# A gather engine relieved column by column: two columns copied by ScalarE, one by VectorE, through registers loaded from finished 16-bit addresses

## The chip, the cores and the metric

The kernel runs on one core of a Trainium2 chip. The metric is the device time of one execution in microseconds. Before the change the median of three runs is 7898.7 us (7895.71 to 7898.76). The five engines are called here as the profile calls them: PE is TensorE, DVE is VectorE, ACT is ScalarE, POOL is GpSimd, SP is SyncE, which only issues transfers. A trailing q (ACTq, SPq, POOLq) means the sequencer of that engine, which reads the instructions, works on registers and hands work to the engine.

## The reference

A graph network of two layers on 12,500 nodes of 96 features and 400,000 edges of 32 features, all float32. The edges are sorted by their destination `dst`; `src` is random.

```python
h = relu(layernorm(x))                      # per node, over 96 features
def conv(X, W_msg, W_edge, W_root, b):
    msg = X[src] @ W_msg + edge_attr @ W_edge          # one row of 96 per edge
    agg = segment_max(msg, dst)                        # empty segments give 0
    return agg + X @ W_root + b
c1 = leaky_relu(conv(h, ...)); c2 = leaky_relu(conv(c1, ...))
return x + c2
```

## The kernel before, in words

**Nodes.** A first pass (`norm`) normalizes the nodes, turns them so that the features lie on 96 partitions (`feat_t`, 96 x 12,500, which stays in SBUF), multiplies them with `W_msg` and stores the products as a table of rows in HBM (`msg_table`). A middle pass (`mid`) does the same for the second layer, and a last pass (`fin`) adds the input and stores the result.

**Edges.** Each partition owns 3125 consecutive edges, worked on in 125 chunks of 25 columns: a column is one edge for each of the 128 partitions. Per chunk and layer:

- SP loads the indices `ids`, one column of `src` onto a single partition (`picks`), and the edge features `attr`, and stores finished rows `run` (`ids_loads`, `attr_loads`, `edge_store`).
- POOL gathers 24 of the 25 columns, one indirect DMA each: 128 rows of `msg_table` into `rows` (L386).
- The 25th column is not gathered. ACT takes it from `feat_t`: for each of its 128 edges, it copies one column of 96 features into `pick_t` (L705), and PE multiplies the 128 columns with `W_msg` (L548). The position of each copy is read at run time: a TENSOR_LOAD (L702) reads 32 node numbers from `picks` into 32 registers of ACTq, and ahead of each copy one register operation (L704) turns the node number into an address. A chunk has four such loads, two before ACT's copies of `pen` and `attr_t` (L721 to L727) and two behind them.
- PE turns `attr` (L520), in layer 0 builds a histogram of the destinations from one-hot tiles (L507), and then for each group of four columns adds up edge product (L540) and gathered rows (L543) in a PSUM bank. It waits for all 24 gathers of the chunk first.
- DVE runs the segmented maximum column by column (L958: a new row is the maximum of the message and the row before plus a penalty), and in layer 0 makes the one-hot tiles (L935, L938) and adds the histogram (L964).

Chunk buffers form a ring of three (`RING`): what loads, gathers or picks for chunk k waits until the messages of chunk k-3 are made (`msg_ready`). The order on each engine is written out by hand; semaphores alone connect the engines. A Fori loop holds three chunks in its body.

Of the kernel before, what the change touches and what calls it, by code (L numbers as in the profile page):

```python
# [20 lines left out]

# [6 lines left out]
F32 = mybir.dt.float32  # L28
BF16 = mybir.dt.bfloat16
I32 = mybir.dt.int32  # L30
ACT = mybir.ActivationFunctionType
# [31 lines left out]
PICKED = 1  # L63
TG = T - PICKED
BATCH = 32
# [18 lines left out]

def freed_columns(g):
# [7 lines left out]
assert P * EPP == E and CHUNKS * T == EPP and LEFT > 0 and len(BANK_OF) == NQ and T % 4 == 1 and P % BATCH == 0  # L93


def build(nc, x, src, dst, edge_attr, w_msg, w_edge, w_root, bias, out):
    with ExitStack() as ctx:  # L97
# [12 lines left out]

        msg_table = [nc.dram_tensor(f"msg_table{l}", (N, D), F32).ap() for l in range(2)]
# [9 lines left out]
        src_columns = src.rearrange("(p k t) -> k t p", p=P, t=T)  # L121
# [4 lines left out]

        ident = sb("ident", [P, P])
# [19 lines left out]
        x_in = rows[0:NP, :, :].rearrange("p c n -> p (c n)")[:, 0:NR * GT * D].rearrange("p (b n) -> p b n", b=NR)  # L147
        node_in = sb("node_in", [P, NR, GT * D])
        msg_out = sb("msg_out", [NP, NR, GT * D])

        feat_t = sb("feat_t", [D + 1, N])
        feat_by_tile = feat_t[:, :].rearrange("d (p n) -> d n p", n=NODES)
        picks = sb("picks", [1, RING, PICKED * P], I32)
        pick_t = sb("pick_t", [D, RING, PICKED * P])
# [42 lines left out]
        ones_made = sem("ones_made")  # L197
        hot_made, hist_done, hist_added = sem("hot_made"), sem("hist_done"), sem("hist_added")
# [17 lines left out]
        class EdgePhase:  # L216

            def __init__(s, name):
                s.attr_loaded, s.ids_loaded = sems(name + "_attr_loaded", RING), sems(name + "_ids_loaded", RING)
                s.picks_loaded, s.picked = sems(name + "_picks_loaded", RING), sem(name + "_picked")  # L220
# [17 lines left out]

        def gathered_by(ph, last, c, t):


            return ph.last_gathered[t // 4] if last and c == LAST else ph.gathered[c]
# [10 lines left out]
        edges = [EdgePhase("edge0"), EdgePhase("edge1")]  # L253
# [5 lines left out]
        def _(sp):  # L259
# [16 lines left out]
            def ids_loads(ph, i, c):  # L276

                k = RING * i + c
                wait_slot(sp, ph.gathered[c], 16 * TG * i)
                sp.dma_start(ids[:, c, :], src_chunks[:, k, :]).then_inc(ph.ids_loaded[c], 16)  # L280

                wait_slot(sp, ph.picked, k - RING + 1)
                with nc.allow_non_contiguous_dma(reason="one column of src on one partition"):
# [45 lines left out]
            with sp.Fori(1, NSTEPS) as it:  # L329
                norm_loads(it)  # L330
            for c in range(RING):
# [13 lines left out]
        def _(pool):  # L345
# [28 lines left out]
            def gather_edges(ph, table, tables_stored):  # L374
# [4 lines left out]
                def step(i, slots=RING, last=False):  # L379
                    for c in range(slots):  # L380
# [4 lines left out]
                        for t in range(TG):  # L385
# [40 lines left out]

            gather_edges(edges[0], msg_table[0], norm.stored)
# [8 lines left out]
        def _(pe):  # L436
# [74 lines left out]
            def edge_pass(ph, layer):  # L511
                def step(i, slots=RING, last=False):
                    for c in range(slots):
                        k = RING * i + c

                        pe.wait_ge(ph.attr_loaded[c], 16 * (i + 1))
                        wait_slot(pe, ph.copied, 3 * k)
                        for g, (t, n) in enumerate(QUADS):
                            into = turn_a if g < 4 else turn_b
                            tr = pe.transpose(into[0:n * DE, (g % 4) * P:(g % 4 + 1) * P],  # L520
                                              attr[:, c, t * DE:(t + n) * DE], ident[:, :])
                            if g in (3, NQ - 1):
                                tr.then_inc(ph.turned, 1)
# [4 lines left out]
                        one_by_one = last and c == LAST  # L528
                        if not one_by_one:
                            pe.wait_ge(ph.gathered[c], 16 * TG * (i + 1))  # L530
                        for g, (t, n) in enumerate(QUADS):
                            if one_by_one and layer == 0 and g == HISTOGRAM_LAST:
                                histogram(k)
                            rest = max(0, min(n, TG - t))
# [7 lines left out]
                            if rest:  # L542
                                mm = pe.matmul(to[:, 0:rest * D], ident[:, :], rows[:, c, t * D:(t + rest) * D],  # L543
                                               start=False, stop=True)
                            for u in range(max(t, TG), t + n):
                                if u == TG:
                                    pe.wait_ge(ph.picked, k + 1)
                                mm = pe.matmul(to[:, (u - t) * D:(u - t + 1) * D],  # L548
                                               pick_t[:, c, (u - TG) * P:(u - TG + 1) * P], w_msgs[layer][:, :],
                                               start=False, stop=True)  # L550
                            mm.then_inc(ph.msg_ready, 1)

                step(0)
# [41 lines left out]
        def _(act):  # L595
            act.dma_start(w_msgs[0][:, :], w_msg[0]).then_inc(w_loaded, 16)

# [98 lines left out]

            ids_of = [act.alloc_register(f"pick{n}") for n in range(BATCH)]

            def pick(ph, c, first, last):

                for at in range(first, last, BATCH):
                    act.load(ids_of, picks[0:1, c, at:at + BATCH])  # L702
                    for n in range(BATCH):
                        node = act.snap(ids_of[n], min_val=0, max_val=N - 1)  # L704
                        ins = act.copy(pick_t[:, c, at + n:at + n + 1], feat_t[0:D, bass.ds(node, 1)])  # L705
                return ins

# [323 lines left out]
```

## Time and profile before

| | us |
|---|---|
| median of 3 runs | 7898.7 |
| the profiled execution, its own time | 7905.36 |
| its span, first to last instruction | 7903.6 |
| POOL busy | 5913.8 (75%) |
| ACT busy | 3685.2 (47%) |
| PE busy | 3542.4 (45%) |
| DVE busy | 2892.3 (37%) |

How to read it: the span is one execution's, on the slowest (here the only) core. Busy time leaves out register work, waits and the issuing of DMAs by sequencers, so an engine whose sequencer is at work can be counted as idle; the profile then names "issue" as what ended the idle time. Instructions of one engine overlap: ACT's small copies last 191 ns each and begin more closely than that. The layer 0 edge pass takes the stretch from about 81 to 3843 us, layer 1 that from about 4000 to 7751 us.

### The profile page before, as it was taken

The page shows a single profiled execution, that of the slowest core. Times are in us where ns is not written, and L with a number is a line of the kernel's source. Part 1 is how long each engine was busy: PE and PEld are TensorE (multiplying, and loading weights), DVE is VectorE, ACT ScalarE, POOL GpSimd, SP SyncE. Part 2 cuts the span into 40 slices and gives each one's busy share as a digit, 9 for nine tenths or more (in the row PEclk, how much of TensorE's full clock was granted, in tenths as well). Part 3 has the DMA queues.
Part 4 walks back from the last instruction along what each step waited for, and adds up shares of the span by engine and source line. Part 5 has one row for each costly group of instructions (what it writes and reads, how often), then busy time and mean ns, then how long its engine had stood idle before and what let it go on. Part 6 is the DMA issues. An engine that isn't in the chain of part 4 may idle for free. (4 is left out here: it accounts for less than half of the span.)

```text
span 7903.6 us, 123956 instructions
## 1 busy us (share of the span) xinstructions
PE 3542.4 (45%) x12882; PEld 2268.6 (29%) x12882; DVE 2892.3 (37%) x7095; ACT 3685.2 (47%) x33142; POOL 5913.8 (75%) x6254
## 2 busy tenths in 40 slices
PE   5454444544445444444644344343433434343343
PEld 4333333333333333333532222222222222222223
DVE  5544444444444444444322222222222222222222
ACT  4444444444444444444344444444444444444441
POOL 6777777777777777777777777777777777777776
PEclk9666666666666666666666666666666666666665
DMA  3333333333333333333323333333333333333333
GB/s 106 96 99 92 97 93 97 96 94 98 93 97 92 97 99 93 97 92 97 85 81 97 92 98 92 96 92 97 99 92 96 92 97 96 93 98 92 96 90 103
DMA packets 359316, 750.36 MB, mean 95 GB/s; under 512 B 182440, under 2 KB 195196, under 8 KB 326716
## 3 DMA queue, kind: packets, MB, share of 16 engines
q0 software_dynamic: 198528, 305.34, 17.6%
q1 hardware_dynamic: 150448, 422.60, 15.3%
q10 hardware_dynamic: 9612, 16.35, 0.7%
q14 instruction: 714, 5.85, 0.2%
q8 instruction: 14, 0.23, 0.0%
HBM read 422.02 MB, written 321.80 MB: 94 GB/s over the span
## 5 line engine op out<-in xcount | busy, mean ns | idle before, releaser
L386 POOL DMA_INDIRECT rows<-msg_table,ids x6000 | 5686.0, 948 | 1855.4 <-issue 1842.0
L705 ACT COPY pick_t<-feat_t 96x1 f32 x32000 | 3310.9, 191 | 2171.5 <-issue 2171.5
L958 DVE SCALAR_TENSOR_TENSOR run<-run,pen,bank 128x96 f32<-128x96 f32 x6250 | 1968.2, 315 | 4737.7 <-PE bank L543 4383.5
L540 PE MATMUL bank<-w_blocks,attr_t 128*128 128x384 f32 (+1 forms) x3500 | 1691.8, 571 | 3305.0 <-DMA rows<-msg_table,ids 3223.3
L540 PEld LDWEIGHTS bank<-w_blocks,attr_t 128*128 128x128 f32 (+1 forms) x3500 | 768.9, 234 | 3950.3 <-issue 3522.6
L543 PE MATMUL bank<-rows,ident 128*128 128x384 f32 x3000 | 1457.9, 573 | 0.0
L724 ACT COPY attr_t<-turn_a 128x512 f32<-128x512 f32 x250 | 146.5, 586 | 1724.6 <-PE turn_a L520 1724.6
L543 PEld LDWEIGHTS bank<-rows,ident 128*128 128x128 f32 x3000 | 695.7, 232 | 556.6 <-issue 286.2
L507 PE MATMUL spare_bank<-hot 128*125 128x100 bf16 x3125 | 362.8, 308 | 885.2 <-DVE hot L938 885.2
L507 PEld LDWEIGHTS spare_bank<-hot 128*125 128x125 bf16 x3125 | 342.6, 228 | 921.1 <-DVE hot L938 920.7
L935 DVE TENSOR_TENSOR hot<-iota_bank,node_p 128x3125 bf16<-128x3125 f32 x125 | 426.6, 3413 | 10.4 <-issue 10.3
L938 DVE TENSOR_TENSOR hot<-iota_bank,node_j 128x2500 bf16<-128x2500 f32 x125 | 344.0, 2752 | 0.0
L418 POOL DMA_INDIRECT node_in<-run_rows,end_ids x200 | 193.5, 968 | 65.9 <-issue 54.3
L520 PE MATMUL turn_a<-ident,attr 128*128 128x128 f32 x1000 | 151.6, 273 | 1.1 <-ACT msg_out L648 0.7
L473 PE MATMUL bank<-w_root,feat_t 97*125 97x96 f32 x400 | 100.3, 436 | 78.4 <-DVE node_in L837 78.4
L520 PE MATMUL turn_b<-ident,attr 128*128 128x128 f32 x750 | 123.4, 274 | 0.0
L520 PEld LDWEIGHTS turn_a<-ident,attr 128*128 128x128 f32 x1000 | 118.8, 148 | 1.6 <-ACT msg_out L648 0.9
L473 PEld LDWEIGHTS bank<-w_root,feat_t 97*125 97x125 f32 x400 | 95.2, 325 | 82.8 <-DVE node_in L837 82.7
L548 PE MATMUL bank<-w_msg,pick_t 96*128 96x96 f32 x500 | 115.4, 312 | 0.0
L462 PE MATMUL bank<-w_msg,feat_t 96*125 96x96 f32 x400 | 98.8, 433 | 1.4 <-ACT feat_t L638 1.4
L837 DVE TENSOR_TENSOR node_in<-node_in,bank 125x480 f32<-125x480 f32 x40 | 26.2, 654 | 199.1 <-DMA node_in<-run_rows,end_ids 199.1
L462 PEld LDWEIGHTS bank<-w_msg,feat_t 96*125 96x125 f32 x400 | 95.6, 326 | 2.6 <-issue 2.1
(96 smaller groups left out, 751.2 us busy)
## 6 DMA issues: line engine op xcount, KB each, us to landing
run_rows<-run SPq DMA_DIRECT2D x248, 1200.0 KB, 4.5
attr<-in_edge_attr SPq DMA_DIRECT2D x250, 400.0 KB, 3.3
rows<-msg_table,ids POOLq DMA_INDIRECT x6000, 2.5
msg_table<-msg_out ACTq DMA_DIRECT2D x40, 234.4 KB
out<-msg_out ACTq DMA_DIRECT2D x20, 234.4 KB
rows<-in_x SPq DMA_DIRECT2D x20, 210.0 KB
msg_out<-in_x SPq DMA_DIRECT2D x20, 210.0 KB
ids<-in_src SPq DMA_DIRECT2D x250, 12.5 KB, 1.7
```

The lines of the kernel that those rows point to most:

```text
L386: pool.indirect_dma_start(out=rows[:, c, t * D:(t + 1) * D], out_offset=None, in_=table, in_offset=bass.IndirectOffsetOnAxis(ap=ids[:, c, ...
L418: pool.indirect_dma_start(out=node_in[:, b, j * D:(j + 1) * D], out_offset=None, in_=run_rows, in_offset=bass.IndirectOffsetOnAxis(ap=end_ ...
L462: mm = pe.matmul(bank[b % 2][0:NP, j * D:(j + 1) * D], feat_by_tile[0:D, GT * q + j, :], w_msgs[layer][:, :], start=True, stop=True)
L473: mm = pe.matmul(to[0:NP, j * D:(j + 1) * D], feat_by_tile[:, GT * q + j, :], w_roots[layer][:, :], start=True, stop=True)
L507: mm = pe.matmul(spare_bank[0:NP, 0:NODES], hot_p[:, t, :], hot_j[:, t, :], start=(t == 0), stop=(t == T - 1))
L520: tr = pe.transpose(into[0:n * DE, (g % 4) * P:(g % 4 + 1) * P], attr[:, c, t * DE:(t + n) * DE], ident[:, :])
L540: pe.matmul(to, attr_t[0:n * DE, c, g * P:(g + 1) * P], w_blocks[layer][0:n * DE, 0:n * D], start=True, stop=False)
L543: mm = pe.matmul(to[:, 0:rest * D], ident[:, :], rows[:, c, t * D:(t + rest) * D], start=False, stop=True)
L705: ins = act.copy(pick_t[:, c, at + n:at + n + 1], feat_t[0:D, bass.ds(node, 1)])
L935: dve.tensor_tensor(hot_p, iota_bank[:, 0:NP].unsqueeze(1).to_broadcast([P, T, NP]), node_p[:, bass.ds(T * k, T)].unsqueeze(2).to_broadcas ...
L938: dve.tensor_tensor(hot_j, iota_bank[:, 0:NODES].unsqueeze(1).to_broadcast([P, T, NODES]), node_j[:, bass.ds(T * k, T)].unsqueeze(2).to_br ...
L958: dve.scalar_tensor_tensor(out=run[:, c, t * D:(t + 1) * D], in0=was, scalar=pen[:, c, t:t + 1], in1=bank[BANK_OF[g]][:, s * D:(s + 1) * D ...
```

## The change

For each chunk POOL gathers 22 columns in place of 24; in the third slot of the ring, in layer 0 only, 23 (`POOL_COLUMNS`, which the diff prints). Columns 23 and 24 are copied by ACT, column 22 by DVE, with the same one-column copies from `feat_t`.

DVE computes once, at the start, the finished byte address (`4 * src + start of feat_t`) of each edge in columns 21 to 24 as 16-bit numbers, which SP stores to HBM as `pick_table`. For each chunk SP loads the addresses of four columns onto one partition. A TENSOR_LOAD now reads 16 addresses of 16 bits, and 16 copies follow with no register operation between them. `feat_t` moves to the lowest addresses so that 16 bits reach it. ACT turns `attr_t` out for chunk k+1 after the picks of chunk k, and PE turns `attr` one chunk ahead. The scratch of the dynamic DMAs shrinks to 8192 bytes.

```diff
+POOL_COLUMNS = [[22, 22, 23], [22, 22, 22]]
+WORDS = 2
+FROM = T - 2 * WORDS
+DVE_WORD, ACT_WORD = range(WORDS)
+SCRATCH = 8192
...
+def halves(tg, word):
+    return [h for h in range(2) if FROM + 2 * word + h >= tg]
...
+        def pick(engine, copy, c, word, which, size):
+            def loaded(h, at):
+                addresses = [engine.alloc_register(f"address{next(serial)}") for _ in range(size)]
+                engine.load(addresses, picks_by_column[0:1, c, 2 * word + h, at:at + size])
+                return [engine.snap(a, donate=True, min_val=feat_at, max_val=feat_at + 4 * (N - 1),
+                                    guaranteed_mod_val=0, out_of_modulus=4) for a in addresses]
+            batches = [(h, at) for h in which for at in range(0, P, size)]
+            ready = loaded(*batches[0])
+            for b, (h, at) in enumerate(batches):
+                for n, address in enumerate(ready):
+                    to = (2 * word + h) * P + at + n
+                    ins = copy(pick_t[:, c, to:to + 1], feat_bytes[:, bass.ds(address - feat_at, 4)].bitcast(F32))
+                if b + 1 < len(batches):
+                    ready = loaded(*batches[b + 1])
...
@@ SP, one transfer of picks per chunk
-                    sp.dma_start(picks[:, c, :].rearrange("o (a p) -> o a p", p=P),
-                                 src_columns[bass.ds(k, 1), TG:T, :]).then_inc(ph.picks_loaded[c], 16)
+                    sp.dma_start(picks[:, c, :].rearrange("o (t p) -> o t p", t=2 * WORDS),
+                                 pick_table[:, bass.ds(2 * WORDS * k, 2 * WORDS)].rearrange("p t -> t p")).then_inc(ph.picks_loaded[c], 16)
...
@@ POOL
-                        for t in range(TG):
+                        for t in range(ph.tg[c]):
                             pool.indirect_dma_start(
...
@@ PE, per chunk
+                        if not (last and c == LAST):
+                            turn_attr(*((i, c + 1) if c + 1 < RING else (i + 1, 0)))
...
+                                if u == max(tg, FROM + 2 * ACT_WORD):
+                                    pe.wait_ge(ph.picked_by_act, turns(ph.by_act, i, c))
+                                if u == tg and ph.by_dve[c]:
+                                    pe.wait_ge(ph.picked_by_dve, turns(ph.by_dve, i, c))
...
@@ ACT, per chunk: pen, then the picks, then attr_out of the next chunk
-                        pick(ph, c, 0, PICKED * P // 2)
+                        if ph.by_act[c]:
+                            wait_slot(act, ph.msg_ready, NQ * (k - RING + 1))
+                            act.wait_ge(ph.picks_loaded[c], 16 * (i + 1))
+                            apart(act)
+                            pick(act, act.copy, c, ACT_WORD, halves(ph.tg[c], ACT_WORD), 16).then_inc(ph.picked_by_act, 1)
+                        if not (last and c == LAST):
+                            attr_out(k + 1, (c + 1) % RING)
...
@@ DVE, at the start and per chunk
+                dve.tensor_scalar(pick_addresses[:, :].rearrange("p (k t) -> p k t", t=2 * WORDS),
+                                  src_i.rearrange("p (k t) -> p k t", t=T)[:, :, FROM:T], 4.0, float(feat_at),
+                                  ALU.mult, ALU.add).then_inc(addresses_made, 1)
...
+                            if t == 0 and ph.by_dve[c]:
+                                dve.wait_ge(ph.picks_loaded[c], 16 * (i + 1))
+                                apart(dve)
+                                which = halves(ph.tg[c], DVE_WORD)
+                                pick(dve, dve.tensor_copy, c, DVE_WORD, which, 16).then_inc(ph.picked_by_dve, 1)
```

How the instructions stand on ACT, in the loop body of layer 0 before: the end of a run of picks, the copies of `pen` and `attr_t`, and the start of the next run (an ISA row of L704 is the register operation, L702 the load of 32 registers).

```order
1028 L705 COPY pick_t<-feat_t 96x1
1029 L82 REGISTER_ALU
1030 L721 ISA
1031 L721 COPY pen<-penalty 128x25
1032 L723 ISA
1033 L724 COPY attr_t<-turn_a 128x512
1034 L725 REGISTER_ALU
1035 L726 COPY attr_t<-turn_b 128x256
1036 L727 COPY attr_t<-turn_b 32x128
1037 L702 TENSOR_LOAD picks
1038 L704 ISA
1039 L705 COPY pick_t<-feat_t 96x1
```

The same place on ACT after the change (L277 is the load of 16 registers, L286 the copy).

```order
251 L277 TENSOR_LOAD picks
252 L286 COPY pick_t<-feat_t 96x1 x16
253 L277 TENSOR_LOAD picks
254 L286 COPY pick_t<-feat_t 96x1 x16
255 L88 ISA
256 L772 ISA
257 L773 COPY attr_t<-turn_a 128x512
258 L774 REGISTER_ALU
259 L775 COPY attr_t<-turn_b 128x256
260 L776 COPY attr_t<-turn_b 32x128
```

The register operation ahead of each copy is gone, loads stand every 16 copies in place of every 32, and the copies of `attr_t` come behind all 16 batches of the chunk before.

DVE in the loop body of layer 0 before: the two one-hot tiles, and at once the columns of the segmented maximum.

```order
118 L935 TENSOR_TENSOR hot<-iota_bank,node_p 128x3125
119 L938 REGISTER_ALU
120 L938 TENSOR_TENSOR hot<-iota_bank,node_j 128x2500
121 L955 ISA
122 L958 SCALAR_TENSOR_TENSOR run<-run,pen,bank 128x96
```

The same place on DVE after the change; eight pairs of load and 16 copies stand there, of which the first two and the last are shown.

```order
151 L1006 TENSOR_TENSOR hot<-iota_bank,node_p 128x3125
152 L1009 REGISTER_ALU
153 L1009 TENSOR_TENSOR hot<-iota_bank,node_j 128x2500
154 L1027 ISA
155 L277 TENSOR_LOAD picks
156 L286 COPY pick_t<-feat_t 96x1 x16
157 L277 TENSOR_LOAD picks
158 L286 COPY pick_t<-feat_t 96x1 x16
...
170 L286 COPY pick_t<-feat_t 96x1 x16
171 L1032 ISA
172 L1035 SCALAR_TENSOR_TENSOR run<-run,pen,bank 128x96
```

The picks stand between the one-hot tiles and the segmented maximum of the same chunk, ahead of DVE's wait for the messages.

## Rows read from the trace of the kernel before

**Rows 1.** The waits: who waited for whom, us in total, times, longest.

```profile
DVE run L958 <- PE bank L543: 4383.5, 501, 44.5
...
PE bank L540 <- DMA rows<-msg_table,ids: 3223.3, 248, 34.5
```

**Rows 2.** Groups of instructions: xcount | busy us, mean ns | idle before, releaser.

```profile
L386 POOL DMA_INDIRECT rows<-msg_table,ids x6000 | 5686.0, 948 | 1855.4 <-issue 1842.0 <-DMA msg_table<-msg_out 13.5
...
L958 DVE SCALAR_TENSOR_TENSOR run<-run,pen,bank 128x96 f32<-128x96 f32 x6250 | 1968.2, 315 | 4737.7 <-PE bank L543 4383.5 <-ACT pen L721 147.7 <-DVE run L958 0.7
```

**Rows 3.** POOL alone in two stretches: length, busy (count), clock, DMA share, GB/s.

```profile
1000.00:3000.00 2000.00, 1512.44 (x1600) 0.67 0.34 95
5000.00:7000.00 2000.00, 1512.50 (x1600) 0.67 0.34 95
```

**Rows 4.** ACTq's register loads of L702: count, duration min/median/max in ns.

```profile
L702 ACTq TENSOR_LOAD <-picks x1000: 1938/1961/3443, 93.6 to 7740.6; - x167
```

**Rows 5.** ACTq's register operations of L704, the same columns.

```profile
L704 ACTq FUSED_REGOPS  x32000: 44/44/56, 95.8 to 7745.6; - x199
```

**Rows 6.** ACT in order of time, one chunk (start, us, what, idle before).

```profile
1035.21 0.59 ACT L724 COPY attr_t<-turn_a 128x512 f32<-128x512 f32 x1 [6.20 <-PE turn_a L520]
1035.69 0.38 ACT L726 COPY attr_t<-turn_b 128x256 f32<-128x256 f32 x1
1035.95 0.25 ACT L727 COPY attr_t<-turn_b 32x128 f32<-32x128 f32 x1
1037.78 3.27 ACT L705 COPY pick_t<-feat_t 96x1 f32 x32 [1.57 <-issue]
1042.94 2.18 ACT L705 COPY pick_t<-feat_t 96x1 f32 x21 [1.89 <-issue]
```

**Rows 7.** ACT in order of time, the rest of that chunk.

```profile
1048.56 3.27 ACT L705 COPY pick_t<-feat_t 96x1 f32 x32 [2.08 <-issue]
...
1057.20 0.21 ACT L721 COPY pen<-penalty 128x25 f32 x1
```

**Rows 8.** DVE in order of time, one chunk of layer 0 and the next's one-hot tiles.

```profile
1087.73 1.36 DVE L958 SCALAR_TENSOR_TENSOR run<-run,pen,bank 128x96 f32<-128x96 f32 x4 [14.90 <-PE bank L543]
1089.75 7.31 DVE L958 SCALAR_TENSOR_TENSOR run<-run,pen,bank 128x96 f32<-128x96 f32 x21 [0.65 <-PE bank L543]
...
1097.49 3.42 DVE L935 TENSOR_TENSOR hot<-iota_bank,node_p 128x3125 bf16<-128x3125 f32 x1 [0.25 <-issue]
1100.82 2.75 DVE L938 TENSOR_TENSOR hot<-iota_bank,node_j 128x2500 bf16<-128x2500 f32 x1
```

**Rows 9.** DVE in order of time, one chunk of layer 1.

```profile
5025.28 1.37 DVE L958 SCALAR_TENSOR_TENSOR run<-run,pen,bank 128x96 f32<-128x96 f32 x4 [20.33 <-PE bank L543]
5027.84 7.33 DVE L958 SCALAR_TENSOR_TENSOR run<-run,pen,bank 128x96 f32<-128x96 f32 x21 [1.19 <-PE bank L543]
```

**Rows 10.** Both in order of time: gathers beside DVE's preparations.

```profile
105.74 3.41 DVE L895 SCALAR_TENSOR_TENSOR node_j<-run 128x3125 bf16<-128x3125 f32 x1
106.95 3.02 POOL L386 DMA_INDIRECT rows<-msg_table,ids  x1 [0.30 <-issue]
...
109.26 0.15 DVE L903 TENSOR_TENSOR seam<-edge_f 128x1 f32<-128x1 f32 x1
109.32 0.15 DVE L904 TENSOR_TENSOR seam<-edge_f 128x1 f32<-128x1 f32 x1
109.39 0.15 DVE L905 TENSOR_TENSOR seam<-edge_f 128x1 f32<-128x1 f32 x1
...
110.28 0.95 POOL L386 DMA_INDIRECT rows<-msg_table,ids  x1 [0.30 <-issue]
...
110.80 0.15 DVE L915 CAST seam_ids<-seam 128x1 int32<-128x1 f32 x1
```

**Rows 11.** SPq's transfers of picks: issues and time to landing.

```profile
L284 SPq DMA_DIRECT2D picks<-in_src x250: 512/539/627, 56.8 to 7663.6; - x125
...
DMA to landing us min/median/max: 2.1/2.1/3.4
```

More of the change, by code:

```diff
@@ L82, in wait_slot, with turns @@
         engine.wait_ge(semaphore, count)
+def halves(tg, word):
+    return [h for h in range(2) if FROM + 2 * word + h >= tg]
+def turns(columns, i, c):
+    each = [int(n > 0) for n in columns]
+    return sum(each) * i + sum(each[:c + 1])
 def freed_columns(g):
@@ L278, in ids_loads @@
                 k = RING * i + c
-                wait_slot(sp, ph.gathered[c], 16 * TG * i)
+                wait_slot(sp, ph.gathered[c], 16 * ph.tg[c] * i)
                 sp.dma_start(ids[:, c, :], src_chunks[:, k, :]).then_inc(ph.ids_loaded[c], 16)
-                wait_slot(sp, ph.picked, k - RING + 1)
-                with nc.allow_non_contiguous_dma(reason="one column of src on one partition"):
-                    sp.dma_start(picks[:, c, :].rearrange("o (a p) -> o a p", p=P),
-                                 src_columns[bass.ds(k, 1), TG:T, :]).then_inc(ph.picks_loaded[c], 16)
+                if ph.by_act[c]:
+                    wait_slot(sp, ph.picked_by_act, turns(ph.by_act, i - 1, c))
+                    apart(sp)
+                if ph.by_dve[c]:
+                    wait_slot(sp, ph.picked_by_dve, turns(ph.by_dve, i - 1, c))
+                    apart(sp)
+                with nc.allow_non_contiguous_dma(reason="the addresses of a column onto one partition"):
+                    sp.dma_start(picks[:, c, :].rearrange("o (t p) -> o t p", t=2 * WORDS),
+                                 pick_table[:, bass.ds(2 * WORDS * k, 2 * WORDS)].rearrange("p t -> t p")).then_inc(ph.picks_loaded[c], 16)
             def attr_loads(ph, i, c):
@@ L511, in edge_pass, with turn_attr @@
             def edge_pass(ph, layer):
+                def turn_attr(i, c):
+                    k = RING * i + c
+                    pe.wait_ge(ph.attr_loaded[c], 16 * (i + 1))
+                    wait_slot(pe, ph.copied, 3 * k)
+                    for g, (t, n) in enumerate(QUADS):
+                        into = turn_a if g < 4 else turn_b
+                        tr = pe.transpose(into[0:n * DE, (g % 4) * P:(g % 4 + 1) * P],
+                                          attr[:, c, t * DE:(t + n) * DE], ident[:, :])
+                        if g in (3, NQ - 1):
+                            tr.then_inc(ph.turned, 1)
                 def step(i, slots=RING, last=False):
@@ L533, in step @@
                                 histogram(k)
[L534 removed]
+                            rest = max(0, min(n, tg - t))
                             if one_by_one and rest:
@@ L695, in fin_pass @@
                     step(it)
[L697 to L706, printed above, removed]
@@ L708, in edge_pass, with attr_out, step @@
-            def edge_pass(ph, turned, setup=None):
-                def step(i, slots=RING):
+            def edge_pass(ph, turned, setup=None):
+                def attr_out(k, c):
+                    wait_slot(act, ph.msg_ready, NQ * (k - RING + 1))
+                    act.wait_ge(ph.turned, 2 * k + 1)
+                    act.copy(attr_t[:, c, 0:4 * P], turn_a[:, 0:4 * P]).then_inc(ph.copied, 1)
+                    act.wait_ge(ph.turned, 2 * k + 2)
+                    act.copy(attr_t[:, c, 4 * P:(NQ - 1) * P], turn_b[:, 0:(NQ - 5) * P]).then_inc(ph.copied, 1)
+                    act.copy(attr_t[0:DE, c, (NQ - 1) * P:NQ * P], turn_b[0:DE, (NQ - 5) * P:(NQ - 4) * P]
+                             ).then_inc(ph.copied, 1)
+                def step(i, slots=RING, last=False):
@@ L710, in step @@
                     for c in range(slots):
                         k = RING * i + c
-                        wait_slot(act, ph.msg_ready, NQ * (k - RING + 1))
-                        act.wait_ge(ph.picks_loaded[c], 16 * (i + 1))
-                        apart(act)
-                        pick(ph, c, 0, PICKED * P // 2)
-                        if setup is not None and isinstance(k, int) and k == 0:
-                            setup()
                         wait_slot(act, ph.columns, T * (k - RING + 1))
@@ L731, in edge_pass @@
                 act.wait_ge(turned, NT * NG)
+                if setup is not None:
+                    setup()
+                attr_out(0, 0)
                 step(0)
@@ L734, in edge_pass @@
                     step(i)
-                step(FULL, LEFT)
+                step(FULL, LEFT, last=True)
             norm_pass()
@@ L965, in step @@
                                               ).then_inc(hist_added, 1)
+                dve.wait_ge((norm if layer == 0 else mid).copied, NT * NG)
                 step(0)
```

74 lines of the change are left out of this document (40 added, 34 removed).

## The prediction

> **What bounds the kernel now.** I read the waits first. DVE waits 4383.5 us for PE's messages and PE waits 3223.3 us for gathered rows [rows 1]; both end at POOL, so the question is whether POOL itself ever waits. The groups by line answer it: 6000 gathers are busy for 5686.0 us, and 1842.0 us of the idle time before them is "issue", time in which POOL waited for nothing that the trace shows [rows 2]. Two stretches of 2000 us, one in each layer, hold 1600 gathers each [rows 3], that is 1.250 us per gather without exception: 24 gathers are a chunk's 30.0 us. The other engines follow this beat.
>
> Per chunk, the others have this much to do. DVE in layer 0: from the first column at 1087.73 to the end of the next chunk's one-hot tiles at 1103.57, 15.8 us [rows 8]; in layer 1 from 5025.28 to 5035.17, 9.9 us, gaps that wait for PE included [rows 9]. ACT: from the `attr_t` copy at 1035.21 to the end of the `pen` copy at 1057.41, 22.2 us [rows 6, 7], of which I have to know what each part costs, since ACT gets a second column.
>
> **ACT's copies, taken apart.** A run of 32 copies takes 3.27 us, so one begins every (3.27 - 0.19) / 31 = 99 ns, with 1.89 to 2.08 us of idle time ahead of a run [rows 6, 7]. The register operation of each copy takes 44 ns on ACTq [rows 5]; 55 ns are left for the copy itself. The load of 32 registers takes 1.961 us there [rows 4], 61 ns per register or 15.3 ns per byte, and explains the idle 1.89. Can the load hide? The idle time behind the three `attr_t` copies is 1.57 us instead of 1.89 [rows 6]: this load began while ACT still worked on what had been handed over. So the sequencer runs ahead of the engine, if the engine is the slower one; before the change it was not, since 99 ns of sequencer work lie behind each copy.
>
> How fast ACT itself can follow: the `attr_t` copies last 0.59 and 0.38 us, and the next begins 0.48 and 0.26 us after each [rows 6], 0.11 us before their end. A copy of 0.19 us may then begin every 0.08 to 0.09 us; I take 0.09.
>
> **The change part by part.**
>
> POOL. Layer 0 has 42 + 42 chunks of 22 gathers and 41 of 23 = 2791, layer 1 has 125 x 22 = 2750; together 5541, 459 fewer. At 1.250 us, -574 us. A chunk becomes 27.5 us (28.75 for one with 23).
>
> ACT. A chunk has 16 batches of 16 copies. Sequencer per batch: 16 x 0.055 = 0.88 us, the load, and some 0.03 to start. The load of 16 registers of 16 bits is in no row. Bounds from the row of 32 registers of 32 bits: a quarter by bytes, 0.49 us; half by registers, 0.98 us; all of it, 1.96 us, if the cost is fixed; nothing below 0.49 has a reason. I take 0.6, near the byte end, because it reads contiguous bytes of one partition, and keep the rest for the rivals. Batch: 0.88 + 0.6 + 0.03 = 1.51 us against 16 x 0.09 = 1.44 us for the engine: the sequencer is the slower, and nothing is exposed beyond it. 16 x 1.51 = 24.2, and 1.2 us for `pen` and `attr_t` (0.48 + 0.26 + 0.25 + 0.21 [rows 6, 7]) make 25.4 us. That is 2.1 us under POOL's 27.5. ACT remains hidden for any load up to (27.5 - 1.2) / 16 - 0.91 = 0.73 us.
>
> The Trainium skill gives two figures here. Its page "DMA: Bandwidth & Descriptors" (Latency and other measured facts) puts a floor of about 600 ns under a tensor_load; read as the whole price it gives the 25.4 us above, read as a fixed part (0.6 plus a quarter of the remaining 1.36, 0.94 us) it gives 16 x 1.85 + 1.2 = 30.8 us and is the second rival. The trace can't tell, since it has loads of one size only. Its page "ScalarE: Activation LUTs" (What ACT_TABLE_LOAD costs) says that back-to-back ACTIVATEs overlap by about 93 ns; by that a copy begins every 98 ns, the chunk is 26.3 us, and the margin halves. The overlap of 0.11 us in the rows is a little larger than the page's.
>
> DVE. The picks of one column are 8 batches. Small instructions on DVE begin 0.065 us apart (109.26 to 109.39 for two steps [rows 10]); 16 x 0.065 + 0.6 + 0.03 = 1.67, times 8 = 13.4 us. Layer 0: 15.8 + 13.4 = 29.2 us in two chunks of three, 15.8 in the third, a mean of 24.7 against POOL's 27.9. Layer 1: 9.9 + 13.4 = 23.3 against 27.5. Even with a load of 0.98 us the means are 26.7 and 26.3. So DVE falls behind by under 2 us in two chunks and recovers in the third; POOL does not feel it, because a gather waits only for the messages of three chunks earlier, some two chunks (55 us) of slack. PE, which waits for picks only ahead of its sixth group of columns, starts its first four groups while DVE picks, into four banks.
>
> PE. One matmul per group of gathered rows becomes shorter or goes, two of pick columns come on; with 3223 us of waiting [rows 1] this costs nothing. Turning `attr` a chunk ahead matters only so that ACT finds it ready: PE turns chunk k+1 at once after chunk k-1, and ACT gets there 25 us later.
>
> Transfers. Picks now move 512 numbers of 2 bytes instead of 128 of 4. A landing takes 2.1 us [rows 11]; four times that, 8.4 us, is the upper bound, and hidden by the same two chunks. SP's queue holds ids, picks, attr and the store of one chunk; the wait for DVE's picks of chunk k-3 stands ahead of the attr transfer, and that chunk is long done. The load of all of `src` at the start (1.6 MB beside the first node loads) and the address table cost between 0 and 5 us; the first gather waits for the stored table of the first pass anyway. I take 2.
>
> Ends of the layers. In the last chunk of a layer the picks must be done when the last gather lands. DVE begins them when chunk 124's predecessor is through and may be 3 us late; two layers, +6 us with the bounds 0 and 15.
>
> **Sum.** 7905.4 (the profiled execution) - 574 + 2 + 6 = 7339 us. That execution was 6.7 us above the median of the runs, so 7333 us for the median.
>
> **Rivals.**
>
> 1. ACT becomes the bound, mildly. Loads of 0.73 to 0.88 us, or an engine that can't begin copies faster than the 99 ns seen plus some exposed load. For it: the margin is 2.1 us of 27.5, the load was never measured in this form, and the middle of its bounds, 0.74, is just at the limit. Against: the load hides behind queued copies in the row that shows it. Price: ACT's chunk less 27.6, times 250; a typical 28.5 us gives +225, 7560 us.
>
> 2. ACT becomes the bound, and the kernel slower. Place: ACTq, the load of each batch. If 16 registers cost half of 32 whatever their width, 0.98 us, the batch is 0.88 + 0.98 + 0.03 = 1.89 us and the chunk 31.4 us, 1.4 more than before: 7899 + 250 x 1.4 + 8 = 8257 us. It decides from 30.0 us per chunk on, that is a load above 0.89 us. For it: 61 ns per register is what a register-by-register read would show. Against it: the row is as well met by 15.3 ns per byte.
>
> 3. DVE's copies hold POOL back. While DVE worked on the whole width with two inputs in SBUF until 109.15, a gather lasted 3.02 us instead of 0.95 [rows 10]. If each one-column copy did this, POOL would lose up to 128 x 0.065 = 8.3 us in each of the 84 + 125 chunks with DVE picks: 7333 + 209 x 8.3 = 9070 us; with a tenth of that 7510 us. Against: the gather at 110.28 lasted 0.95 us while DVE worked on one-column tiles, one of them the one-input CAST at 110.80 [rows 10]. The Trainium skill's page "SBUF — State Buffer" (section "SBUF: two separate sides") calls this the "DVE blocks DMA" trap and names the fp32 `tensor_copy` from SBUF to SBUF, which is this copy; that rule is why the rival has a chance at all.
>
> That the change does not do what it says I leave out: the compiled order has no register operation between the copies on either engine.
>
> **How the numbers follow.** Forecast (POOL still the bound) 0.75; rival 1 0.11; rival 2 0.09; rival 3 0.04; anything else 0.01. The likeliest case alone spans 7315 (no cost at the start and the ends, layers that end a little sooner) to 7360. The range of 8 in 10 takes in this case and the nearer half of rival 1: 7300 to 7560. About 0.2% (16 us) is what a measurement of this kernel can tell from no change. Faster: 0.75 + 0.11 + a small part of rival 3 = 0.88. Slower: rival 2 and most of rival 3, 0.11. Same: 0.01.
>
> **What the changed profile would show.** If I am right: 5541 gathers, still about 0.947 us long with "issue" as the only idle time ahead of them, and 800 gathers per 1000 us; TENSOR_LOADs on ACTq of 0.5 to 0.7 us; ACT's copies beginning less than 95 ns apart on average over a batch with its load; ACT waiting for PE's turned `attr` once per chunk by some 2 us. Rival 1 or 2: that wait is gone, POOL has waits for PE's messages, and the loads last 0.75 us or more. Rival 3: gathers with a median above 0.95 us in chunks with DVE picks, and layer 0's third chunk free of it. The forecast fails if the load of 16 is much above 0.73 us, or if ACT can't take a one-column copy every 0.1 us.

## The result and the profile after

| | before | after |
|---|---|---|
| median of the runs, us | 7898.65 (4 runs, 7895.71 to 7898.76) | 18105.84 (4 runs, 18101.3 to 18110.75) |
| ratio after/before | | 2.2925, 95% interval [2.2885, 2.2965] |
| span of the profiled execution, us | 7903.6 | 18106.8 |
| gathers of POOL in 2000 us of layer 0 and of layer 1 | 1600, 1600 | 625 (1000:3000), 616 (11000:13000) |
| register load of the picks on ACTq, median | 1961 ns, 32 registers | 3372 ns, 16 registers |

The forecast was 7333 us, 7.2% faster. The kernel is 129% slower.

The waits of the changed kernel (who <- whom: us in total, times, longest) answer to [rows 1]:

```profile
ACT pick_t L286 <- issue: 10900.8, 3994, 10.8
POOL rows L446 <- PE bank L617: 10316.2, 239, 46.4
...
DVE run L1035 <- PE bank L617: 6433.5, 250, 50.7
PE bank L617 <- ACT pick_t L286: 6405.4, 250, 50.7
```

Read them as a chain, from the end to the source. POOL, whose idle time before was all but 13.5 us "issue" [rows 2], now waits for PE 239 times, about once per chunk, up to 46.4 us. PE's L617 is the matmul of the picked columns, and it waits for ACT's copies, 250 times. ACT's copies wait for "issue": for nothing that the trace shows of other engines, so the time is their own sequencer's. The page's chain that ended last says the same in shares:

```profile
issue 57%; ACT 34%; ACTq 6%; POOL 1%; PE 1%; DMA 0%; DVE 0%; POOLq 0%; SPq 0%; DVEq 0%
```

What the sequencer does in that time is in the view of the load's line (count, then duration min/median/max in ns), which answers to [rows 4]:

```profile
L277 ACTq TENSOR_LOAD <-picks x4000: 3357/3372/10762, 131.5 to 17950.7; - x191
L277 DVEq TENSOR_LOAD <-picks x1672: 3580/3586/10379, 132.3 to 17922.3; - x186
```

Half as many registers, a quarter of the bytes, and 1.7 times the time. ACT in order of time, one chunk in layer 0 (start, us, what, idle before), answers to [rows 6, 7]:

```profile
5006.96 0.21 ACT L784 COPY pen<-penalty 128x25 f32 x1 [1.17 <-DVE run L1035]
5016.75 1.58 ACT L286 COPY pick_t<-feat_t 96x1 f32 x16 [9.58 <-issue]
5020.67 1.58 ACT L286 COPY pick_t<-feat_t 96x1 f32 x16 [2.34 <-issue]
...
5075.73 1.58 ACT L286 COPY pick_t<-feat_t 96x1 f32 x16 [2.31 <-issue]
5077.22 0.57 ACT L773 COPY attr_t<-turn_a 128x512 f32<-128x512 f32 x1
...
5078.12 0.21 ACT L784 COPY pen<-penalty 128x25 f32 x1
```

A chunk lasts from 5006.96 to 5078.12, 71.2 us: 16 batches, one every 3.91 us, are 62.6; the first batch waits 7.2 us longer than the others; the copies of `attr_t` and `pen` are the rest. Over 116 chunks of each layer the copies of `pen` follow each other at 70.8 us on average: 250 x 70.8 = 17700 us, and the 400 us left are as many as the kernel before spends outside its chunks (7904 - 250 x 30.0).

POOL's and DVE's own work is what it was: the gathers, 459 fewer, take 946 ns as in [rows 2], beside DVE's copies too, as the timeline shows.

```profile
L446 POOL DMA_INDIRECT rows<-msg_table,ids x5541 | 5243.6, 946 | 12141.9 <-PE bank L617 10316.2
```

```profile
5025.32 0.94 POOL L446 DMA_INDIRECT rows<-msg_table,ids  x1 [0.30 <-issue]
...
5025.88 0.38 DVE L286 COPY pick_t<-feat_t 96x1 f32 x5
```

DVE has the same trouble, hidden behind ACT's: its batches of one column begin 4.11 us apart.

```profile
5037.91 1.06 DVE L286 COPY pick_t<-feat_t 96x1 f32 x16 [3.05 <-issue]
5042.02 1.06 DVE L286 COPY pick_t<-feat_t 96x1 f32 x16 [3.05 <-issue]
```

The page's DMA issues (KB each, us to landing) show a second thing. Before, these transfers landed after 4.5, 3.3 and 1.7 us:

```profile
run_rows<-run SPq DMA_DIRECT2D x248, 1200.0 KB, 9.9
attr<-in_edge_attr SPq DMA_DIRECT2D x250, 400.0 KB, 8.2
...
ids<-in_src SPq DMA_DIRECT2D x250, 12.5 KB, 10.2
```

Two questions follow. Why does a load of 16 registers take 3.37 us: the 16-bit form, the count, the alignment, or what runs beside it? And why is a load at the start of each chunk slower still? In the chunk above it is the first, which alone lasts 9.49 us.

### The profile page after: what moved, and what is told of

Read it like the earlier page. It is cut to its first block, busy times and chain, and to the rows that moved or that the text cites. A ratio compares the mean times of both kernels' runs of the same rounds, so it can differ in the third digit from the quotient of the medians.

```text
span 18106.8 us, 157714 instructions
## 1 busy us (share of the span) xinstructions
PE 4186.1 (23%) x13800; PEld 2813.8 (16%) x13800; DVE 4655.2 (26%) x33848; ACT 6685.0 (37%) x65142; POOL 5474.1 (30%) x5795
## 4 chain that ended last, share of the span: by engine, by line
issue 57%; ACT 34%; ACTq 6%; POOL 1%; PE 1%; DMA 0%; DVE 0%; POOLq 0%; SPq 0%; DVEq 0%
ACT pick_t L286 33%; ACTq L277 6%; POOL node_in L478 1%; ACT attr_t L773 1%; ACT attr_t L775 0%; PE bank L523 0%; PE bank L617 0%; ACT attr_t L776 0%; ACT pen L784 0%; DMA seam_rows<-run_rows,seam_ids 0%; PE bank L607 0%; DMA node_in<-run_rows,end_ids 0%; PE spare_bank L509 0%; DVE run L1035 0%; PE turn_a L509 0%
## 5 line engine op out<-in xcount | busy, mean ns | idle before, releaser
L286 ACT COPY pick_t<-feat_t 96x1 f32 x64000 | 6346.9, 187 | 10970.1 <-issue 10900.8
L446 POOL DMA_INDIRECT rows<-msg_table,ids x5541 | 5243.6, 946 | 12141.9 <-PE bank L617 10316.2
L607 PE MATMUL bank<-w_blocks,attr_t 128*128 128x384 f32 (+1 forms) x3500 | 1901.6, 636 | 6345.0 <-DVE run L1035 6315.2
L286 DVE COPY pick_t<-feat_t 96x1 f32 x26752 | 1786.9, 140 | 5977.5 <-issue 5975.7
L617 PE MATMUL bank<-w_msg,pick_t 96*128 96x96 f32 x1418 | 464.1, 427 | 6405.4 <-ACT pick_t L286 6405.4
L610 PE MATMUL bank<-rows,ident 128*128 128x384 f32 (+2 forms) x3000 | 1424.4, 563 | 0.0
L617 PEld LDWEIGHTS bank<-w_msg,pick_t 96*128 96x128 f32 x1418 | 352.5, 294 | 6506.7 <-ACT pick_t L286 6464.0
L1006 DVE TENSOR_TENSOR hot<-iota_bank,node_p 128x3125 bf16<-128x3125 f32 x125 | 426.2, 3410 | 298.3 <-issue 295.8
L580 PE MATMUL turn_a<-ident,attr 128*128 128x128 f32 x1000 | 265.4, 421 | 2.5 <-ACT attr_t L776 1.4
L580 PEld LDWEIGHTS turn_a<-ident,attr 128*128 128x128 f32 x1000 | 216.9, 243 | 3.9 <-issue 2.3
L580 PEld LDWEIGHTS turn_b<-ident,attr 128*128 128x128 f32 x750 | 144.2, 203 | 0.0
## 6 DMA issues: line engine op xcount, KB each, us to landing
ids<-in_src SPq DMA_DIRECT2D x250, 12.5 KB, 10.2
```

The costliest lines, as they stand in the source:

```text
L286: ins = copy(pick_t[:, c, to:to + 1], feat_bytes[:, bass.ds(address - feat_at, 4)].bitcast(F32))
L446: pool.indirect_dma_start(out=rows[:, c, t * D:(t + 1) * D], out_offset=None, in_=table, in_offset=bass.IndirectOffsetOnAxis(ap=ids[:, c, ...
L607: pe.matmul(to, attr_t[0:n * DE, c, g * P:(g + 1) * P], w_blocks[layer][0:n * DE, 0:n * D], start=True, stop=False)
L617: mm = pe.matmul(to[:, (u - t) * D:(u - t + 1) * D], pick_t[:, c, (u - FROM) * P:(u - FROM + 1) * P], w_msgs[layer][:, :], start=False, st ...
L1006: dve.tensor_tensor(hot_p, iota_bank[:, 0:NP].unsqueeze(1).to_broadcast([P, T, NP]), node_p[:, bass.ds(T * k, T)].unsqueeze(2).to_broadcas ...
```

## The experiments

### The load by itself

A kernel of its own, without the network: it copies `x` to `out` and reads registers from partition 0, on ACT and then on DVE. The copy of `x` lands after 16.5 us; from then on hardly anything else moves (DMA share 0.02 and less). Each form is measured eight times, followed by one copy that uses the last register.

```
engine.load(regs[0:16], words[0:1, 64:80])    # 32-bit; also 1, 4, 8, 32 of them
engine.load(regs[0:16], words[0:1, 65:81])    # 32-bit, begun 4 bytes further
engine.load(regs[0:16], halfs[0:1, 64:80])    # 16-bit; also 1, 4, 8
```

> No graph network here: the kernel only copies x to the output and measures register loads of different forms, first on ACT, then on DVE, eight times each: 1, 4, 8, 16 and 32 numbers of 32 bits from a row that begins at a multiple of 16 bytes, 16 such numbers begun 4 and 8 bytes past it, and 1, 4, 8 and 16 numbers of 16 bits. Theory A (width: a row of 32-bit numbers is read four at a time, 16-bit numbers one at a time, some 0.21 us each): 32-bit loads of 16 take about 1.0 us and of 4 about 0.25 to 0.4 us; 16-bit loads of 4, 8, 16 take 0.85, 1.7 and 3.4 us, and so the same number of registers costs over three times as much. Theory B (a cost per register that a busy memory raised to 0.21 us in the changed kernel, whatever the width): with no other traffic, 16 numbers of either width take about 1.0 us. Theory C (alignment alone): 32-bit loads begun off a multiple of 16 bytes take 3.4 us, and 16-bit ones on it 1.0 us.

The loads' lines, columns as above. First 32-bit, aligned: 1, 4, 8, 16 and 32 registers; then 16 registers begun 4 bytes off; then 16-bit: 1, 4, 8 and 16.

```profile
L35 ACTq TENSOR_LOAD <-nodes x8: 300/301/488, 13.9 to 146.1; - x8
L37 ACTq TENSOR_LOAD <-nodes x8: 318/318/323, 14.6 to 146.5; - x8
L39 ACTq TENSOR_LOAD <-nodes x8: 542/544/549, 15.0 to 146.9; - x8
L41 ACTq TENSOR_LOAD <-nodes x8: 1012/1020/1020, 15.7 to 147.6; - x8
L43 ACTq TENSOR_LOAD <-nodes x8: 1957/1963/1964, 16.8 to 148.8; - x8
L45 ACTq TENSOR_LOAD <-nodes x8: 3437/3437/3442, 18.9 to 150.9; - x8
...
L49 ACTq TENSOR_LOAD <-nodes x8: 274/274/279, 26.1 to 158.0; - x8
L51 ACTq TENSOR_LOAD <-nodes x8: 886/892/897, 26.5 to 158.4; - x8
L53 ACTq TENSOR_LOAD <-nodes x8: 1704/1705/1706, 27.5 to 159.4; - x8
L55 ACTq TENSOR_LOAD <-nodes x8: 3357/3358/3359, 29.3 to 161.2; - x8
```

This settles the first question. The 3.36 us are the load's own price, with a chip next to idle around it: theory A. Traffic (B) can't be the cause, and alignment alone (C) can't either, for the 16-bit rows begin at a multiple of 16 bytes too. The 16-bit form costs (3358 - 274) / 15 = 206 ns per register. The 32-bit form costs the same for one register and for four (301 and 318 ns), then (1963 - 318) / 7 = 235 ns for each further four, 59 ns per register. These steps look as if four registers were read at a time when their 32-bit numbers lie in 16 aligned bytes. Begun 4 bytes off, a 32-bit load of 16 costs 3437 ns, about what single reads would cost. (8 bytes off: 3438.) DVE's sequencer has the same steps, 1098 ns for 16 aligned and 3581 ns for 16 of 16 bits.

### 32-bit addresses in the changed kernel, and the table turned

Two edits, crossed. One makes the addresses 32-bit, kept in `attr_t`, which is unused then, because the SBUF is full. The other turns the table once on PE, so that the 512 addresses of a chunk are one contiguous row of DRAM instead of 512 single numbers.

```
-pick_table = nc.dram_tensor("pick_table", (P, CHUNKS * 2 * WORDS), U16)
+pick_table = nc.dram_tensor("pick_table", (P, CHUNKS * 2 * WORDS), I32)
-picks = sb("picks", [1, RING, P * 2 * WORDS], U16)
+picks = sb("picks", [1, RING, P * 2 * WORDS], I32)
```

> The changed kernel with 32-bit addresses in place of 16-bit ones and nothing else (the address tile lies in a tile not yet in use, for lack of room). Theory A (width of the load): the loads of 16 fall from 3.37 to about 1.0 us, a batch of copies on ACT from 3.91 to about 1.6 us, a chunk by 16 x 2.3 = 37 us, and the time from 18106 to about 8900 us, less if the stall at each chunk's start shrinks too. Theory B (the loads are slow because the scattered transfer of 512 numbers onto one partition holds the memory): nothing falls, about 18000 us.

```
-pick_table = nc.dram_tensor("pick_table", (P, CHUNKS * 2 * WORDS), U16)
+pick_table = nc.dram_tensor("pick_table", (CHUNKS, 2 * WORDS * P), U16)
-sp.dma_start(picks[:, c, :].rearrange("o (t p) -> o t p", t=2 * WORDS),
-             pick_table[:, bass.ds(2 * WORDS * k, 2 * WORDS)].rearrange("p t -> t p"))
+sp.dma_start(picks[:, c, :], pick_table[bass.ds(k, 1), :])
```

> The changed kernel with its 16-bit addresses kept, but the table in HBM turned once at the start, so that the addresses of a chunk are one contiguous row of 1 KB instead of 512 numbers of 2 bytes in 512 places. Theory A (two separate causes): the loads stay at 3.37 us, only the long first load of each chunk (9 to 10 us) and the slow fetch of the next instructions go; 6 to 8 us per chunk, so about 18106 - 250 x 7 = 16350 us. Theory B (the transfer is the cause of the slow loads): about 7700 us.

> The changed kernel with both: 32-bit addresses and one contiguous row per chunk. Theory A: loads of 16 at about 1.0 us, batches of 1.5 to 1.6 us, a chunk of 25 to 27 us on ACT, so that POOL with 27.5 us is the bound or nearly, and the time is what the prediction forecast, 7330 to 7500 us. Theory B' (ACT still cannot do two columns): ACT's chunk is over 28 us, POOL waits for PE's messages, and the time is 7600 us or more.

| median us (ratio to before) | 512 single numbers | one row |
|---|---|---|
| 16 bits | 18105.8 (2.2925) | 17079.2 (2.1629 [2.1585, 2.1672]) |
| 32 bits | 7777.9 (0.9850 [0.983, 0.9869]) | 7631.3 (0.9665 [0.9649, 0.9681]) |

The width alone is worth 10328 us in one column of the table and 9448 in the other; the layout is worth 1027 us with 16 bits and 147 with 32. The first row here is the load with 32 bits and single numbers, the second with 16 bits and one row:

```profile
L277 ACTq TENSOR_LOAD <-picks x4000: 1003/1020/3984, 125.9 to 7622.0; - x191
```

```profile
L280 ACTq TENSOR_LOAD <-picks x4000: 3357/3368/5851, 121.4 to 16918.2; - x191
```

The medians are those of the load alone (1020, 3358). Of the expectations, theory A held for the 16-bit row in kind, but 4.1 us per chunk went and not 7 (16350 was expected). With both edits the time is 7631 us, above 7600: theory B', ACT still can't do two columns.

The second question has half an answer. With the row, the longest load falls from 10762 to 5851 ns, and SP's transfers land sooner:

```profile
run_rows<-run SPq DMA_DIRECT2D x248, 1200.0 KB, 4.7
attr<-in_edge_attr SPq DMA_DIRECT2D x250, 400.0 KB, 3.2
...
ids<-in_src SPq DMA_DIRECT2D x250, 12.5 KB, 4.3
```

So the transfer of 512 two-byte numbers is what slowed its neighbours, the slow load among them: 1027 / 250 = 4.1 us per chunk. Not only register loads suffer: DVE's one-hot tile of L1006, which has no register load right before it, waits for "issue" for 295.8 us in 39 times in the changed kernel, and for 121.5 us in as many with the row. It is not the number of elements alone, for with 512 four-byte numbers the longest load is 3984 ns. The expectation for the 32-bit kernel with single numbers (8900 us) was too high by some 1100 us; it still held a stall of the size seen, and `attr` lands there after 4.6 us instead of 8.2. Whether the two-byte writes or the single reads of the 16-bit load meet there was not taken apart.

### ACT alone, and one column

With the 16-bit form kept, POOL gathers 23 or 24 columns, so that DVE picks none, and ACT two or one.

```
-POOL_COLUMNS = [[22, 22, 23], [22, 22, 22]]
+POOL_COLUMNS = [[23, 23, 23], [23, 23, 23]]
```

> The changed kernel with its 16-bit addresses, but DVE picks no column: POOL gathers 23 in every chunk, ACT copies the last two as before. Theory: ACT's 16 batches set a chunk at 71.2 us by themselves and DVE's column costs nothing on top; then the time stays at 18106 us (17950 to 18150, the low end if the loads of the two sequencers disturb each other a little). Rival: the 16-bit loads of ACTq and DVEq wait for one another at the same partition; then ACTq's loads become clearly shorter than 3.37 us (3.0 or less) and the time falls by 3% or more, below 17500 us.

Measured 18100.2 us, 2.2933 [2.2888, 2.2979], the load's median 3367 ns, so the two sequencers don't wait for one another. DVE's column, with its own loads of 3.59 us, cost nothing beside ACT's: ACT's sequencer alone sets this time.

```
-POOL_COLUMNS = [[22, 22, 23], [22, 22, 22]]
+POOL_COLUMNS = [[24, 24, 24], [24, 24, 24]]
```

> The changed kernel with its 16-bit addresses, but DVE picks no column and ACT only one: POOL gathers 24 per chunk, as in the kernel before, and 8 batches of 16 remain. Theory: a batch costs 3.91 us wherever it stands, so a chunk loses 8 of them, 31.3 us, and becomes 71.2 - 31.3 = 39.9 us: 18106 - 250 x 31.3 = 10281 us (10100 to 10450). It is then the 16-bit loads alone that make this kernel slower than the one before, at the same number of columns per engine. Rival: the second column of ACT brought the trouble (a full queue, the transfer of 512 numbers in its way), and the 16-bit form costs little in one column; then POOL's 30.0 us are again the bound and the time is 7900 to 8100 us.

Measured 10349.3 us, 1.3113 [1.3087, 1.3139]. The 2000 batches that went were worth (18105.8 - 10349.3) / 2000 = 3.88 us each. With the columns of the kernel before on every engine, the new way of loading addresses is 31% slower. Of the 39.8 us per chunk, 8 x 3.91 = 31.3 are batches, above POOL's 30.0 already; the slow load at the chunk's start and the `attr_t` and `pen` copies are the rest. The transfer of single numbers is in this 31% too; a kernel with one column for ACT and the row was not run.

### More registers per load

```
-pick(act, act.copy, c, ACT_WORD, halves(ph.tg[c], ACT_WORD), 16)
+pick(act, act.copy, c, ACT_WORD, halves(ph.tg[c], ACT_WORD), 32)
```

> The version with 32-bit addresses in one row per chunk, but ACT loads 32 registers at a time instead of 16. Theory: the sequencer takes 1.96 + 32 x 0.034 = 3.05 us per 32 copies instead of 2 x 1.555 = 3.11, the engine 32 x 0.0926 = 2.96; so ACT's chunk falls by 0.5 us from the sequencer, and a little more if fewer loads meet the transfers at the chunk's start: 7631 - 250 x 0.5 = 7506 us (7450 to 7570). Rival: the first load of a chunk, which nothing hides, becomes longer by 0.94 us and eats the gain: 7600 to 7750 us.

Measured 9305.7 us, 1.1789 [1.177, 1.1809]: 1674 us slower than with 16, far outside both. ACT in order of time:

```profile
5002.49 3.06 ACT L289 COPY pick_t<-feat_t 96x1 f32 x32 [0.93 <-issue]
5006.48 3.06 ACT L289 COPY pick_t<-feat_t 96x1 f32 x32 [0.93 <-issue]
```

Its load of 32 registers, columns as above:

```profile
L280 ACTq TENSOR_LOAD <-picks x2000: 1951/1966/4367, 120.7 to 9148.6; - x182
```

32 copies every 3.99 us, where the same view with 16 per load has no gap in 105 copies:

```profile
5039.84 10.26 ACT L289 COPY pick_t<-feat_t 96x1 f32 x105
```

(10.26 - 0.187) / 104 = 96.9 ns per copy, 1.55 us per batch. Take the median load off and divide by 16, and a copy costs the sequencer (1.55 - 1.02) / 16 = 33 ns. The changed kernel gives the same on ACTq, (3.91 - 3.37) / 16 = 34 ns, and on DVEq, (4.11 - 3.59) / 16 = 33 ns. So in a batch of 16 the sequencer hands over all copies in 0.53 us and begins the next load while the engine still works; all three agree with my model, in which it runs ahead without limit. With 32 it doesn't: the model gives 1.97 + 32 x 0.033 = 3.02 us, measured are 3.99. The engine, at (3.06 - 0.187) / 31 = 92.7 ns per copy, is busy for 2.97 of these; 1.02 us of the load are exposed and 0.94 lie behind copies, those of ten. So it seems that about ten copies can be handed over ahead. This limit rests on one batch size; a batch of 16 can't show it, since (16 - 10) x 92.7 ns is 0.56 us, nearly the 0.53 that handing over takes anyway.

Eight exposures of 1.02 us are 8.2 us per chunk. The kernel with 16 per load loses 16 x (1.55 - 1.48) = 1.1 us of the same kind, so 7.1 us more should be lost; measured are 6.7 (1674 / 250). An estimate for loads of 8, from 544 ns and 33 ns per copy: 0.81 us per batch, 101 ns per copy, worse than the 96.9 measured with 16. It was not run.

### A batch moved from ACT to DVE

The version with 32 bits and one row is faster than before, but POOL makes 1559 and 1528 gathers per 2000 us, and ACT is busy for 90% of both stretches:

```profile
1000.00:3000.00 2000.00, 1101.94 (x4381) 739.63 (x4381) 1361.64 (x7891) 1804.73 (x18032) 1469.64 (x1559) 0.70 0.34 97
5000.00:7000.00 2000.00, 1022.42 (x2712) 645.99 (x2710) 1124.09 (x10574) 1794.89 (x17979) 1441.82 (x1528) 0.67 0.34 97
```

(Busy us of PE, PEld, DVE, ACT and POOL, with their counts; clock, DMA share, GB/s.) ACT is now the bound, by 0.8 us per chunk in layer 0 and 1.3 in layer 1. One batch of 16 copies is worth 1.55 us.

```
+s.act_picks.append(mine[:len(mine) - moved])
+s.dve_picks.append(others + mine[len(mine) - moved:])
-pick(act, act.copy, c, ACT_WORD, halves(ph.tg[c], ACT_WORD), 16)
+pick(act, act.copy, c, ph.act_picks[c], 16)
```

> The version with 32-bit addresses in one row per chunk; in every chunk the last 16 copies of ACT's second column are made by DVE instead (ACT 15 batches, DVE 9, or 1 in layer 0's third chunk). Theory: ACT's 28.65 and 28.8 us per chunk were the bound; less one batch of 1.56 us they are 27.1 and 27.2, under POOL's 27.9 and 27.5, and POOL sets the pace again: 7631 - 125 x (28.65 - 27.9) - 125 x (28.8 - 27.5) = 7375 us (7340 to 7480). POOL then makes 1590 to 1600 gathers per 2000 us. Rival: the pace of 28.7 us came from DVE or from the transfers at the start of each chunk and not from ACT's sum; then DVE's ninth batch adds to it, and the time is 7600 to 7750 us.

> As the one before, but two batches of ACT go to DVE in each chunk of layer 1 and in layer 0's third chunk. Theory: POOL is the bound already with one batch moved, so this gains nothing more than the jitter of ACT's first loads, 0 to 30 us below it. Rival: ACT was still the bound there (its chunk longer than I reckon); then this is lower by up to 125 x 0.8 = 100 us. Third: DVE with 24 to 26 us per chunk comes too close to POOL's 27.5, and it is slower by 50 us or more.

One batch moved: 7374.5 us, 0.9343 [0.9328, 0.9359], where 7375 was expected; an agreement so close is in part luck, for the sum's terms are rounded to 0.05 us and more, 6 us per layer. This kernel is faster than both the one before and the one of the change. Two moved: 7456.4 us, 0.9446 [0.943, 0.9462], the third case, 82 us slower than one. The two waits of PE that decide, one batch moved and then two:

```profile
PE bank L614 <- DMA rows<-msg_table,ids: 1176.5, 209, 29.8
...
PE bank L614 <- DVE run L1049: 1071.0, 195, 19.4
```

```profile
PE bank L614 <- DVE run L1049: 2100.0, 203, 18.5
```

Layer 1's stretch of both, in the same order (columns as above):

```profile
5000.00:7000.00 2000.00, 990.26 (x2828) 593.04 (x2827) 1257.78 (x12244) 1771.56 (x17677) 1511.73 (x1603) 0.71 0.35 101
```

```profile
5000.00:7000.00 2000.00, 848.23 (x2767) 531.09 (x2768) 1304.26 (x13066) 1622.85 (x16130) 1474.64 (x1564) 0.68 0.35 98
```

With one batch moved PE waits for gathered rows 209 times, and POOL makes 1603 gathers per 2000 us in both layers and waits for nearly nothing but "issue", so POOL is again the bound:

```profile
L453 POOL DMA_INDIRECT rows<-msg_table,ids x5541 | 5240.6, 946 | 1722.0 <-issue 1696.4
```

With two, that wait falls to 350.5 us, PE waits for DVE instead, and POOL falls to 1564 in layer 1: DVE is the bound there. The balance is one batch wide.

## Why the prediction was wrong

**The step that failed** is the load of 16 registers, in the part on ACT. I bounded it between 0.49 us (by bytes) and 1.96 us (the whole of the wider load in [rows 4]) and took 0.6; it is 3.37. Both ends came from one row of one form, and both assumed that what is narrower and fewer can't cost more. My choice of 0.6 added a second error: "it reads contiguous bytes", when the price follows the number of reads, as far as the steps show, and not that of bytes. The row showed 61 ns per register; the loads alone show steps of 235 ns for four registers, a gain which the 16-bit form gives up. And rival 1 called 0.74 us the middle of the bounds, which is the middle of the lower two values; that of 0.49 to 1.96 is 1.2, beyond both decision points. The 32-bit load of 16, 1.02 us, is the "half by registers, 0.98" that I gave to rival 2.

By the prediction's own formula with the measured load, a batch is 0.88 + 3.37 + 0.03 = 4.28 us and a chunk 16 x 4.28 + 1.2 = 69.7; rival 2's sum gives 7899 + 250 x 39.7 + 8 = 17832 us, 1.5% under the measured time. That closeness is luck: two other errors cancel, handing over (5.9 us per chunk too much) and the slow load at a chunk's start (7.2 us in the chunk shown, no term of the sum). Place and mechanism of rival 2 were right, the price of its one term was 5.6 times too small in the forecast, and a chance of 0.09 was far too low for a rival whose decision point, 0.89 us, lay within the bounds.

The Trainium skill has two figures for such a load. "DMA: Bandwidth & Descriptors" (Latency and other measured facts) puts a floor of about 600 ns under a tensor_load; the runs show 274 to 301 ns for one register, so it is neither floor nor price here. "Runtime: NRT & Kernel Launch" (Instruction fetch mechanics) says of loads from HBM that they cost about 200 ns per register even in bulk. The 16-bit form shows 206 ns from SBUF, the aligned 32-bit form 59.

**Other terms.**

- ACT's engine: 0.09 us per copy was right, (1.58 - 0.187) / 15 = 93 ns.
- Handing over a copy: I took 55 ns, it is 33 to 34. This is why two columns come so near to fitting with 32 bits: with 55 ns and a load of 1.02 us rival 2's sum gives 16 x 1.93 + 1.2 = 32.1 us per chunk and 7899 + 250 x 2.1 + 8 = 8432 us; measured are 7631.
- That load and copies overlap: right in kind, but the cover ends at about ten copies, 0.94 us. The prediction had no such limit. In its 16-copy batches it made no difference; the experiment with 32 registers came out 1800 us above its expectation because of it.
- The transfer of the picks: "hidden by the same two chunks" held for its landing, since no engine waits for `picks` in the waits, but not for what it did to a load at the start of each chunk, 7.2 us more than the others in the chunk shown. A cost to its neighbours was no term of the sum.
- POOL: 5541 gathers of 946 ns, right; each at 1.25 us holds only where POOL is last, as in the version with one batch moved (1603 per 2000 us).
- DVE: a batch at 1.67 us was forecast and takes 4.11 with 16 bits. 8 x 4.11 + 9.9 = 42.8 us for a chunk of layer 1 is above POOL's 27.5, so DVE would have been a bound too, hidden here by ACT's 71. With 32 bits it takes 1.62, near the forecast by luck: the load is 1.10 us and not 0.6, a copy 33 ns of the sequencer and not 65.
- Rival 3, DVE's copies lengthen the gathers: false, the gathers take 946 ns beside 26752 copies. The Trainium skill's "SBUF — State Buffer" (section "SBUF: two separate sides") says that GpSimd can't write the descriptors of its DMAs while DVE runs such a copy, the "DVE blocks DMA" trap. With copies of one column these 946 ns show no such effect.
- The start (+2) and the layers' ends (+6) can't be read in 18106 us. In the version with one batch moved, POOL's -574 and these +8 would give 7898.65 - 566 = 7333; measured 7374.5. So the forecast for a kernel in which POOL is the bound was 42 us too low, 0.6%, though this version also turns the table and gives DVE a ninth batch.

## What to carry over

Measure the load of registers in the very form that the kernel will use before counting on it: 16 aligned 32-bit numbers cost less than a third of anything narrower or shifted, and saving bytes there loses time. A sequencer hides its loads only behind what is already queued, here about ten copies; a load that outlasts them is exposed, and a larger load isn't better for being rarer. And where a sum has a decision point inside the bounds of a term that no row shows, the chances have to follow from those bounds, the whole of them.

## What the runs showed that I had not expected

- Register loads from SBUF on ACTq: 301, 318, 544, 1020 and 1963 ns for 1, 4, 8, 16 and 32 aligned 32-bit numbers; 3437 for 16 begun 4 bytes off; 274, 892, 1705 and 3358 for 1, 4, 8 and 16 numbers of 16 bits. DVEq is 5 to 14% slower in each.
- Handing over one copy with its address in a register costs a sequencer 33 to 34 ns, on ACTq and DVEq. At most 0.94 us of a load, about ten ACT copies, was hidden: 16 registers per load make a kernel of 7631 us, 32 make one of 9306.
- A transfer of 512 single two-byte numbers onto one partition lengthened its neighbours' landings from 4.3 to 10.2 us (`ids`) and 3.2 to 8.2 us (`attr`), and the longest register load from 5.9 to 10.8 us. What in it does so stays open.
